# Three-layer graph attention: where SyncE issues mask and scores, and where VectorE does three pieces of work in the last layer

### What does this kernel compute?

```python
mask = adj + eye > 0
for l in range(3):
    si, sj = x @ attn_w[l, :256], x @ attn_w[l, 256:]
    scores = si[:, :, None] + sj[:, None, :] + attn_b[l]
    scores = where(scores >= 0, scores, 0.2 * scores)
    attn = softmax(where(mask, scores, -inf))
    h = layernorm(x + attn @ x, g1[l], beta1[l])
    ff = gelu(h @ W1[l] + b1[l]) @ W2[l] + b2[l]       # 256 -> 1024 -> 256
    x = layernorm(h + ff, g2[l], beta2[l])
out = layernorm(x0 + x)                                 # no gain, no shift
```

### Which lines change?

On SyncE, the storing of sj becomes a function of its own. In the step at an edge between layers the order behind the storing of z was: W2's load, the loads of zt, the storing of sj, the load of sj_rows, the mask. It becomes: the storing of sj, W2's load, the load of sj_rows, the mask, the loads of zt. In the steps of the last layer that store y, the order was: y, zt, the storing of sj, sj_rows, the mask. It becomes: the mask, the storing of sj, zt, sj_rows, y. The other steps keep their order.

On VectorE, in the steps that store y, the low parts 2 and 3 of the hidden activations are made after the first and the second half of the mix's addition, instead of after both halves and after the statistics of the first half and an aggregation. The second half of the third normalisation's statistics, and its aggregation, go behind the masked scores and their minimum.

```diff
@@ -450,10 +450,15 @@
                     sp.dma_start(zt_raw[c * Q:(c + 1) * Q, :, :, :].rearrange("p a n r -> p a (n r)"),
                                  quarters[c]).then_inc(zt_in, 16)
 
-            def spread_sj(u):
+            def store_sj(u):
 
                 sp.wait_ge(sj_blocks_done, u - 1)
                 sp.dma_start(sj_parts, sj_blocks[:, :]).then_inc(sj_stored, 16)
+
+            def spread_sj(u, stored=False):
+
+                if not stored:
+                    store_sj(u)
                 if not (isinstance(u, int) and u == 2):
                     hold(sp, neg_scores_done, u)
                 hold(sp, sj_stored, 16 * (u - 1))
@@ -535,6 +540,20 @@
                     load_w1_halves(last_of + 1)
                 if mix:
                     store_z(t + 2)
+                if dots and out:
+                    load_mask(t + 4)
+                    store_sj(t + 4)
+                if last_of is not None:
+                    store_sj(t + 4)
+                    load_w2(last_of + 1)
+                    spread_sj(t + 4, stored=True)
+                    load_mask(t + 4)
+                if mix:
+                    load_zt(t + 2)
+                if dots and last_of is None:
+                    spread_sj(t + 4, stored=out)
+                    if known and not out:
+                        load_mask(t + 4)
                 if out:
                     n = t - 2 - LAST
                     if not (isinstance(n, int) and n == 0):
@@ -542,14 +561,6 @@
                     hold(sp, y_done, G * n + G)
                     sp.dma_start(y_dram[bass.ds(group(t - 2) * G, G), :, :].rearrange("b i d -> i b d"), by_graph(y)
                                  ).then_inc(stored, 16)
-                if last_of is not None:
-                    load_w2(last_of + 1)
-                if mix:
-                    load_zt(t + 2)
-                if dots:
-                    spread_sj(t + 4)
-                if dots and known:
-                    load_mask(t + 4)
                 if piece is not None:
                     store_piece(*piece)
                 if raw is not None:
@@ -1348,13 +1359,18 @@
                     statistics2(t - 1, 1)
                 if mix:
                     add_mix(t + 2, 0)
+                    if not out:
+                        add_mix(t + 2, 1)
+                low(2)
+                if mix and out:
                     add_mix(t + 2, 1)
-                low(2)
+                    low(3)
                 if mix:
                     statistics1(t + 2, 0)
                 if close:
                     aggregate2(t - 1)
-                low(3)
+                if not (mix and out):
+                    low(3)
                 if mix:
                     statistics1(t + 2, 1)
                 if before_last:
@@ -1371,18 +1387,18 @@
                 if before_last:
                     scale_tail(t - 1, 0)
                 low(6)
-                if out and scores:
-                    statistics3(t - 2, part=1)
                 if before_last:
                     scale_tail(t - 1, G // 2)
                 low(7)
                 if out and not scores and not before_last:
                     statistics3(t - 2)
-                if out and not before_last:
-                    aggregate3(t - 2)
                 if scores:
                     masked_scores(t + 3, kept)
                     leaky_minimum(t + 3)
+                if out and scores:
+                    statistics3(t - 2, part=1)
+                if out and not before_last:
+                    aggregate3(t - 2)
                 if mix:
                     z_blocks(t + 2)
                 if dots:
```

### Where does the old version spend its time?

How to read it: one execution, slowest core, us unless ns; L and a number is a source line. 1 busy time by engine, 2 the same in 40 slices (tenths; PEclk the granted TensorE clock), 3 DMA queues, 4 the chain that set the end, 5 groups by cost and what they waited for, 6 DMA issues and landing times.

```text
span 1221.7 us, 27394 instructions
## 1 busy us (share of the span) xinstructions
PE 1184.9 (97%) x7697; PEld 1077.9 (88%) x7697; DVE 1056.9 (87%) x2989; ACT 1073.7 (88%) x1917; POOL 797.9 (65%) x646
## 2 busy tenths in 40 slices
PE   2999999999999999999999999999999999999997
PEld 2788999999999988999999999998999888888996
DVE  7998898888888888888888888888899999999747
ACT  4889999999999989999999999998999988998863
POOL 3787777766654346545654554354588887888896
PEclk9999999999999999999999999999999999999999
DMA  6664522332221444222322221243332433333421
GB/s 211 199 209 130 179 98 89 95 111 78 78 70 53 139 129 144 92 86 88 90 83 87 70 70 53 70 149 117 100 105 86 121 99 108 104 106 107 134 87 52
DMA packets 120464, 130.72 MB, mean 107 GB/s; under 512 B 13992, under 2 KB 98636, under 8 KB 120396
## 3 DMA queue, kind: packets, MB, share of 16 engines
q1 hardware_dynamic: 118652, 127.55, 32.9%
q10 hardware_dynamic: 1744, 2.36, 0.6%
HBM read 83.51 MB, written 46.37 MB: 106 GB/s over the span
## 4 chain that ended last, share of the span: by engine, by line
PE 72%; DMA 7%; DVE 6%; issue 5%; POOL 5%; SPq 2%; ACT 2%; POOLq 0%; DVEq 0%; ACTq 0%
PE ps_hid L1528 22%; PE ps_mlp L1581 11%; PE ps_mlp L1576 11%; PE ps_mlp L1577 11%; PE ps_hid L1532 11%; PE ps_mix L1460 4%; DMA blocked<-masks 4%; DMA sj_parts<-sj_blocks 3%; POOL w_raw L680 2%; SPq L450 1%; PE ps_scores L1482 1%; DVE dot_junk L986 1%; DVE neg_scores L1047 1%; POOL scratch L638 1%; DVE stats L1104 1%
## 5 line engine op out<-in xcount | busy, mean ns | idle before, releaser
L1576 PE MATMUL ps_mlp<-w_hi,act_hi 128*128 128x256 f32 x1528 | 378.2, 285 | 0.5 <-ACT act_hi L888 0.5
L1577 PE MATMUL ps_mlp<-w_lo,act_hi 128*128 128x256 f32 x1528 | 374.7, 283 | 0.0
L1171 DVE TENSOR_TENSOR act_lo<-ps_hid,act_hi 128x512 fp32r<-128x512 f32 x384 | 261.7, 682 | 107.6 <-ACT act_hi L888 106.5
L885 ACT ACTIVATE ps_hid<-ps_hid,cols 128x512 f32<-128x512 f32 x384 | 253.8, 661 | 53.5 <-PE ps_hid L1532 37.5
L1576 PEld LDWEIGHTS ps_mlp<-w_hi,act_hi 128*128 128x128 f32 x1528 | 292.6, 191 | 2.6 <-ACT act_hi L888 0.7
L1577 PEld LDWEIGHTS ps_mlp<-w_lo,act_hi 128*128 128x128 f32 x1528 | 293.0, 192 | 1.9
L351 POOL TENSOR_TENSOR X<-X,g_rows 128x1024 f32 (+1 forms) x46 | 113.6, 2470 | 216.6 <-ACT X L831 216.6
L1528 PE MATMUL ps_hid<-ht_hi,w_hi 128*128 128x512 f32 x764 | 239.9, 395 | 4.0 <-DVE act_lo L1171 3.9
L888 ACT ACTIVATE act_hi<-ps_hid 128x512 fp32r<-128x512 f32 x384 | 229.9, 599 | 12.1
L1532 PE MATMUL ps_hid<-ht_lo,w_hi 128*128 128x512 f32 x764 | 236.4, 390 | 0.9 <-DVE ht_lo L1163 0.9
L1528 PE MATMUL ps_hid<-ht_hi,w_lo 128*128 128x512 f32 x764 | 236.2, 390 | 0.0
(11 more groups left out here) (114 smaller groups left out, 1910.2 us busy)
## 6 DMA issues: line engine op xcount, KB each, us to landing
zt_raw<-z_parts SPq DMA_DIRECT2D x188, 128.0 KB, 2.8
z_parts<-res SPq DMA_DIRECT2D x46, 512.0 KB, 2.6
sj_rows<-sj_parts SPq DMA_DIRECT2D x46, 256.0 KB, 5.3
blocked<-masks SPq DMA_DIRECT2D x32, 256.0 KB, 5.6
w_raw<-in_x_dram SPq DMA_DIRECT2D x16, 512.0 KB, 6.0
out_dram<-w_raw SPq DMA_DIRECT2D x15, 512.0 KB, 3.2
w_raw<-in_L_gnn_W_dram SPq DMA_DIRECT2D x4, 1024.0 KB, 8.4
X<-in_x_dram SPq DMA_DIRECT2D x4, 1024.0 KB, 7.3
```

Of the source, the lines that this page charges most:

```text
L885: act.activation(ps_hid[c % 3][:, :], ps_hid[c % 3][:, :], ACT.Gelu, bias=col(b1_cols, u, c)).then_inc(gelu_done, 1)
L1171: dve.tensor_tensor(act_lo[:, c, :], ps_hid[c % 3][:, :], act_hi[:, c, :].bitcast(F32), ALU.subtract).then_inc(act_lo_done, 1)
L1576: pe.matmul(dst, act_hi[:, c, tok], w2_hi[:, c, :], start=(c == 0), stop=False)
L1577: pe.matmul(dst, act_hi[:, c, tok], w2_lo[:, c, :], start=False, stop=False)
```

### How fast was the old version?

| | before |
|---|---|
| median of 3 runs | 1223.59 us (1222.84 to 1223.98) |
| the profiled execution | 1223.68 us, of which the trace spans 1221.7 us |
| TensorE busy | 1184.9 us, 97% of the span |
| VectorE busy | 1056.9 us, 87% |
| ScalarE busy | 1073.7 us, 88% |
| GpSimd busy | 797.9 us, 65% |
| chain that ended last, by engine | PE 72%, DMA 7%, DVE 6%, issue 5%, POOL 5% |
| granted TensorE clock, mean | 0.993 |

### What did the forecast say?

The prediction took TensorE to set the pace, 24.33 us a last-layer step where undisturbed. Its terms summed to at most 5.4 + 0.9 + 1.0 + 0.8 = 8.1 us, about 7.4 expected: 1216.2 us, between 1214.7 and 1219.9.

### Faster or slower?

The edit hardly moved the run time (+0.40%).

| | before | after |
|---|---|---|
| median | 1223.42 us (1222.55 to 1224.01) | 1228.07 us (1227.60 to 1229.32) |
| ratio to before, 95% interval | 1 | 1.0040 [1.0029, 1.0052] |
| profiled execution, span of the trace | 1221.7 us | 1226.1 us |

The change makes the kernel 4.65 us slower. One more execution of the changed kernel, at a mean granted clock of 0.661, counts in its median (1228.05 us without it) but is left out of its range.

What follows compares the result with a forecast made beforehand.

Steps and rivals of the forecast that it cites:

- The edges: Steps between layers: sj stored ahead of W2's load recovers 0.9 us (second edge), 1.0 us (first), some 0.4 us behind each.
- The circle by way of the mask: Last layer, nine steps: waits from scores through y, sj store and mask cost 5.4 us; the change cuts them.
- Nothing is added but an order ... y is stored later: Edges and last layer: later zt and y's store add no cost; third statistics still end before GpSimd has shifted the residual.
- VectorE is busy for 23.4 us of a step, which just fits into 24.33: Last-layer step: VectorE's 23.4 us of work fits into TensorE's 24.33 us, with hardly a microsecond of slack.
- a way to the other side: Last layer, nine steps: moved pieces make VectorE wait for TensorE's mix, half a microsecond more each, 1228 us; slower: chance 0.03.
- The third statistics: VectorE, steps storing y: the third statistics still end before GpSimd has shifted the residual; no cost counted.
- The 8.1 us: Last layer and both edges: the most to be gained, 5.4 + 0.9 + 1.0 + 0.8 us; about 7.4 us of it expected.
- The circle's term: Last layer, mix at 921.94 to 1146.27 us: nine steps take 224.33 us instead of 219.0, 5.4 us too much.

### Why was the prediction wrong?

The forecast was 1216.2 us, faster; the kernel came out at 1228.07 us, slower than the 1223.42 us before. The main cause is y's store, which the change put last on SyncE's queue in the steps that store y: GpSimd then waited 24.2 us in ten of these steps for the store to land, where it had not waited at all.

**The edges, right.** The forecast was that the dot products sj, stored ahead of W2's load in the step between two layers, would give back nearly all of 2.7 us. The steps there are now undisturbed, 24.3 us, and TensorE's mix behind the second edge starts 2.95 us sooner. Alone, this order makes the kernel 2.24 us faster (1219.79 us against 1222.03 us).

**The circle by way of the mask, right as far as it went.** In the kernel before, the steps of the last layer were set by a circle of waits: VectorE's scores release GpSimd's work on y, SyncE waits for y to store it, the storing of sj and the mask's load stand behind that, and the next scores wait for the mask. The forecast was that mask and sj, issued ahead of y, open it. VectorE indeed no longer waits for the mask in the last layer (6.1 us in the stretch from 865 to 1150 us before, none after), and the old circle does open.

**"Nothing is added but an order ... y is stored later": this step failed, and it is the main cause.** A later store was counted as free because nobody reads y on the chip. But y lies in one buffer, and GpSimd, which next writes into that buffer, waits for the store to land; and in GpSimd's program the following residual and the deviations stand behind that. The change put y's store behind the loads of zt (z, transposed), which wait until VectorE has made ht_lo from the zt before, and behind the load of sj_rows. In the step looked at, the store was thus issued 4.1 us after y was ready instead of 0.27 us, and it landed after 5.7 us (median) instead of 3.2 us. GpSimd then waited 24.2 us in ten steps where it had not waited at all, and since ht_lo itself hangs on those deviations, a new circle closed, longer than the old: the last seven of the eleven steps that store y take 25.7 us on average ((1150.33 - 970.23) / 7), where the old circle had made them 25.0 us ((1146.10 - 970.87) / 7). With y's store alone put back ahead of zt, the kernel is 1.04 us faster than before instead of 4.65 us slower; with VectorE's order of before in both, the same change of place takes it from 1226.24 to 1216.97 us, 9.3 us.

The longer landing goes with the store's place on the queue. That it then shares the DMA engines' time with zt and sj_rows is my guess and not shown; no run took that part alone. The Trainium skill, DMA: Bandwidth & Descriptors, section "Two DMAs through the same engine are not ordered", says that within one queue of one DMA engine descriptors start in order but are pipelined. The traces agree in so far as 512 KB of y land in 3.2 us in front of zt and sj_rows and in 5.7 us behind them; how the time is shared they do not show.

**"VectorE is busy for 23.4 us of a step, which just fits into 24.33": the sum was right and the question was wrong.** The forecast took VectorE's moved pieces to cost nothing because its busy time fits into a step, and that busy time even fell, from 1056.9 to 1047.4 us in the whole kernel. What counts is when one piece is done. TensorE makes the hidden activations in eight products into three banks, and VectorE's low parts, counted from 0, free them; so the eighth product waits for low part 4. Moving low part 3 up left two statistics and an aggregation in a row in front of part 4, which came 0.8 us later; TensorE's weight load waits 0.65 us there, and with y's store back ahead of zt every step takes 24.82 to 24.85 us. This costs 4.0 us (1220.99 us, against 1216.97 us with VectorE's order of before as well). It is hidden behind the larger circle in the changed kernel: with VectorE's order of before and y's store still last, the loss is 4.21 us, not clearly less than 4.65 us. The forecast had named a way to the other side, half a microsecond lost in each step to VectorE's moved pieces, at 1228 us. A loss of that size per step is there, but that the number fits is luck: 1228 us comes from y's store, and the mechanism named, VectorE waiting for TensorE's mix, was not the one, for VectorE made TensorE wait.

The Trainium skill, Perfetto Trace Analysis, section "Optimization Strategy", says that a gap which repeats on the engine that should be saturated can mean too few buffers for the next tile. TensorE's gap of 0.65 us, in each step at the three banks, is of that kind. But the same three banks left no such gap in the first two of these steps in the kernel before, so here the order made it; whether a fourth bank would close it, or a second buffer for y GpSimd's wait, was not tried.

**The third statistics, right.** The forecast let the second half of the third normalisation's statistics go behind the scores at no cost. Their moving alone, with y's store ahead of zt, gives 1217.04 us, as without it (1216.97 us, against kernels before of 1222.19 and 1222.03 us).

**The sizes.** With y's store ahead of zt and VectorE's order of before the gain is 5.06 us, where 7.4 us were forecast for the change. The 8.1 us that were counted as at most to be had were not all there: 1.9 us of the last layer stay in steps of 24.7 to 24.8 us, in which TensorE waits for low parts, and the edges alone give 2.24 us by the clock where the sum had 2.7 us. The circle's term was the one most oversized: from the kernel with the edges alone (1219.79 us) to this one (1216.97 us) opening it gives 2.8 us, where the sum had 5.4.

### What carries over to other kernels?

A transfer that nobody on the chip reads may still be one that somebody waits for: before a store is moved back, look up who next writes its buffer, and what stands behind that writer in its own program. On a queue issued in order, the question for each transfer is not only what it waits for but what its own wait holds up, and a store whose data is ready early should not stand behind a load whose data is ready late. And with a few banks between two engines, what counts is when each piece comes, not the busy time: pulling one piece forward can push the next one past the moment at which it is needed.

### What was not expected of the hardware?

The same 512 KB store took 3.2 us or 5.7 us from issue to landing, by its place on the queue, ahead of the loads of zt and sj_rows or behind them, though the DMA engines' mean share was 0.34 in a step where it took 5.4 us and 0.35 in a step of the kernel that has y's store ahead of zt and VectorE's order of before, where it took 3.2 to 3.3 us. TensorE's busy time hides a short wait: in a step of 25.54 us it counts as busy for 25.05 us, though the same work takes 24.31 us undisturbed. And two slowdowns don't add up: y's store late costs 9.3 us and the low parts' order 4.0 us, each with the other put right, and both together 4.65 + 5.06 = 9.7 us, against the kernel with both put right. I read this as both limiting the same step, so that the longer one sets it.
